# Four bands for the score products, two-expert routed tiles and a reordered schedule in a fused attention and mixture-of-experts block

**Trace summary.** How to read it: one execution, slowest core, us unless ns; L and a number is a source line. 1 busy time by engine, 2 the same in 40 slices (tenths; PEclk the granted TensorE clock), 3 DMA queues, 4 the chain that set the end, 5 groups by cost and what they waited for, 6 DMA issues and landing times.

```text
span 660.6 us, 11099 instructions
## 1 busy us (share of the span) xinstructions
PE 617.9 (94%) x3570; PEld 340.8 (52%) x3570; DVE 486.2 (74%) x1017; ACT 411.1 (62%) x820; POOL 237.3 (36%) x306
## 2 busy tenths in 40 slices
PE   7799989979978899999999999999999999999893
PEld 6465444534434355555555555555555555554342
DVE  7978958666846677877878787777877787777373
ACT  4632446645636466776767766776777766766571
POOL 7840055564754412223322233332323333223011
PEclk9655979997979889999999999999999999999797
DMA  6982311230112331325134522425133613103620
GB/s 192 190 134 90 95 51 51 77 107 30 38 62 64 98 97 49 105 79 177 45 103 120 145 82 83 112 95 153 52 105 90 174 50 103 57 18 114 188 80 17
DMA packets 54561, 62.26 MB, mean 94 GB/s; under 512 B 6856, under 2 KB 38600, under 8 KB 54504
## 3 DMA queue, kind: packets, MB, share of 16 engines
q1 hardware_dynamic: 49640, 51.68, 28.9%
q0 software_dynamic: 4544, 9.35, 4.4%
q10 hardware_dynamic: 320, 0.52, 0.3%
HBM read 27.50 MB, written 16.59 MB: 67 GB/s over the span
## 4 chain that ended last, share of the span: by engine, by line
PE 79%; DVE 8%; ACT 3%; issue 3%; another core or an unknown queue 3%; DMA 1%; POOL 1%; ACTq 0%; SPq 0%; DVEq 0%; POOLq 0%
PE O L1061 18%; PE ST L1049 17%; PE F L1095 16%; PE S L1030 8%; PE F L1107 8%; DVE rowmax L787 3%; PE F L1079 2%; PE F L1001 2%; ACT probs L608 2%; PE F L1017 1%; PE F L977 1%; DVE hid L814 1%; PE ST L1030 1%; DVE hid L807 1%
## 5 line engine op out<-in xcount | busy, mean ns | idle before, releaser
L787 DVE TENSOR_REDUCE rowmax<-S 128x1 f32<-128x512 f32 x490 | 316.0, 685 | 90.9 <-PE S L1030 65.6
L608 ACT ACTIVATE probs<-ST 128x512 f32<-128x512 f32 x490 | 266.3, 596 | 102.3 <-PE ST L1049 75.8
L1030 PE MATMUL S<-kop,qop 62*128 62x512 f32 x490 | 203.5, 492 | 5.7 <-DMA kop<-kparts 3.0
L1049 PE MATMUL ST<-qop,kop 64*128 64x512 f32 x490 | 191.7, 469 | 18.3 <-ACT probs L608 13.6
L1049 PEld LDWEIGHTS ST<-qop,kop 64*128 64x128 f32 x490 | 77.7, 193 | 118.9 <-ACT probs L608 65.2
L1061 PE MATMUL O<-probs,vop 128*32 128x512 f32 x1024 | 131.9, 635 | 0.0
L439 POOL DMA_INDIRECT yt<-ysb,xst x78 | 78.4, 1005 | 130.7 <-DMA yt<-ysb,xst 118.2
L1030 PEld LDWEIGHTS S<-kop,qop 62*128 62x128 f32 x490 | 82.2, 197 | 17.5 <-DVE rowmax L787 13.5
L1095 PE MATMUL F<-xsT,wrt_all 128*128 128x256 f32 x312 | 88.2, 405 | 0.0
L428 POOL DMA_INDIRECT xs<-xn,slot_i x64 | 62.2, 972 | 50.3 <-DVE rowmax L787 36.5
L1095 PEld LDWEIGHTS F<-xsT,wrt_all 128*128 128x128 f32 x312 | 52.8, 189 | 31.5 <-issue 27.4
(11 more groups left out here) (144 smaller groups left out, 572.2 us busy)
## 6 DMA issues: line engine op xcount, KB each, us to landing
wrt_all<-in_wexp SPq DMA_DIRECT2D x39, 384.0 KB
qop<-qparts SPq DMA_DIRECT2D x64, 128.0 KB
kop<-kparts SPq DMA_DIRECT2D x60, 128.0 KB
xs<-xst SPq DMA_DIRECT2D x13, 387.0 KB, 4.9
xst<-xs SPq DMA_DIRECT2D x39, 129.0 KB
base<-in_x SPq DMA_DIRECT2D x8, 256.0 KB, 4.6
qop<-yt SPq DMA_DIRECT2D x8, 256.0 KB, 4.8
kop<-yt SPq DMA_DIRECT2D x8, 256.0 KB, 5.0
```

The lines of the kernel that those rows point to most:

```text
L608: A(probs[:, n % NP, :], st_bank(n)[:, :], ACT.Exp, scale=SCALE).then_inc(s_p, 1)
L787: V.reduce_max(rowmax[hf][:, 1 - k % 2, q // 2 % HC, (2 * q + k // 2) % QT:(2 * q + k // 2) % QT + 1], s_bank(n)[:, :], AX).then_inc(s_mx, 1)
L1030: mm(s_bank(n)[:, :], qop[b % 2][at:at + TERMS, c, t * P:(t + 1) * P], kop[b % 2][at:at + TERMS, c, :], start=True, stop=True, tile_positi ...
L1049: mm(st_bank(n)[:, :], kop[b % 2][at:at + BAND, c, t * P:(t + 1) * P], qop[b % 2][at:at + BAND, c, :], start=True, stop=True, tile_positio ...
```

**Starting point.**

| what | before |
| --- | --- |
| time, median of 3 runs (lowest to highest) | 659.65 us (659.58 to 660.91) |
| time of the profiled execution | 662.38 us |
| its span | 660.6 us |
| busy: PE / DVE / ACT / POOL | 617.9 / 486.2 / 411.1 / 237.3 us |
| instructions | 11099 |
| mean granted TensorE clock | 0.924 |
| share of the last chain: PE / DVE / ACT | 79% / 8% / 3% |

**Computes.**

```python
def attn(x):                     # x: layer-normed, 8 x 512 x 128
    qs = (x @ Wq.T).reshape(b, s, 8, 2, 8)
    ks = (x @ Wk.T).reshape(b, s, 8, 2, 8)
    vs = (x @ Wv.T).reshape(b, s, 8, 16)
    atts = softmax(einsum('bqhif,bkhif->ibhqk', qs, ks_) * 8 ** -0.5)
    o = einsum('bhqk,bkhe->bqhe', atts[0] - diff_weight * atts[1], vs)
    rms = rsqrt(mean(o * o, (-2, -1)) + eps)
    return ((o * rms * norm_w).reshape(b, s, e) @ Wo.T + bo) * (1 - diff_weight)

def ffn(x):                      # 4096 tokens, hidden width 256
    gates = sigmoid(x @ Wg); vals, idx = top_k(gates, 2); w = vals / sum(vals), by expert
    shared = silu(x @ Ws1) * (x @ Ws3) @ Ws2
    routed = sum over e of w[e] * (silu(x @ We1[e]) * (x @ We3[e]) @ We2[e])
    return (shared + routed) / 3

out = x + attn(layernorm(x)) + ffn(layernorm(x))
```

**Change tried.** The bands of the score products are 32 partitions high instead of 64, four instead of two, and hold only the parts that are used, so nothing has to be zeroed. The row maxima no longer ride in the second product: a separate product of two rows adds them into the same bank (`subtract_max`). TensorE issues two score blocks at a time: two for the exponential, two for the maxima, two subtractions. Routed tokens are padded to pieces of 128 instead of 256; a tile of 256 tokens holds two pieces, each with an expert and a weight load of its own, which makes 36 routed tiles instead of 39. The routing steps run a few slots later, the gate products run in two groups of four sequences, all shared tiles run by slot 34, and the gathering and combining, the last unpacking and the last store are in a new order.

```diff
-    PARTS, BAND, STEP = 2, 64, 8
-    TERMS = BAND - PARTS
-    COLS = HM // 2
+    PARTS, BAND, BANDS = 2, 32, 4
+    STEP = PARTS * PARTS
+    COLS = HM // BANDS
     HC = COLS // 2
...
-    RT_TILES = BATCH * SEQ * TOPK // TOK + E - 1
+    PIECES = BATCH * SEQ * TOPK // P + E
+    RT_TILES = PIECES * P // TOK
     TILES = SH_TILES + RT_TILES
     ROWS = RT_TILES * TOK
-    CMAX = BATCH * SEQ // TOK
+    CMAX = BATCH * SEQ // P
...
-    RT_AT = [36 + 2 * r for r in range(RT_TILES)]
-    SH_AT = [0, 2, 4, 6, 8, 10, 12, 14, 18, 22, 26, 30, 34, 116, 122, 126]
+    RT_AT = [38 + 2 * r for r in range(RT_TILES)]
+    SH_AT = [0, 2] + list(range(8, 36, 2))
     TILE_AT = sorted(SH_AT + RT_AT)
     LOAD_Y0 = RT_AT[-1] + 5
-    COMBINE_AT = [LOAD_Y0 + 2 + b for b in range(BATCH - 1)] + [SLOTS]
+    COMBINE_AT = [SLOTS - LEAD + b for b in range(BATCH)]
     NORM_AT = [None, None] + [x - 13 for x in range(2, BATCH)]
+    Z_AT = [-7, -3]
     PREFIX_AT = 4
-    SCAT0 = 7
-    FILLS, FILL_ROWS, FILL_EARLY = 13, 6, 6
+    SCAT0 = 9
+    FILLS, FILL_ROWS, FILL_EARLY = 12, 6, 6
...
-    q_places, k_places = ((0, 4), (1, 5)), ((0, 1), (4, 5))
+    q_places, k_places = ((0, 1), (2, 3)), ((0, 2), (1, 3))
...
+    def weigh_at(slot):
+        even = slot + 2 - slot % 2
+        if slot % 2 == 0 or even >= SLOTS or tile_at(even) is not None:
+            return even, 1
+        return (even, 3) if even % 4 == 0 else (even + 1, 1)
...
+        def y_rows(b):
+            if b < BATCH // 2:
+                at = TOPK * SEQ * b
+                flat = xn[:, :, :].rearrange("p i d -> p (i d)")[:, at:at + TOPK * SEQ]
+                return flat.rearrange("p (k t d) -> p k t d", k=TOPK, d=D)
+            op = (qop[0] if b < BATCH - 2 else kop[0])[:, b % 2 * TOPK:b % 2 * TOPK + TOPK, :]
+            return op.bitcast(f32).rearrange("p k (t d) -> p k t d", d=D)
...
-            return S[n % 2] if n >= 4 * LEAD or n % 4 < 2 else ST[n % 2]
+            return S[n % 2] if n >= 4 * LEAD else (S[0], S[1], ST[0], ST[1], O)[n % 5]
...
             def lay_m(n):
-                par, hf = n // 2 % 2, n % 2
+                hf = n % 2
                 sp.wait_ge(s_mc, n + 1)
-                for h in range(2):
-                    at, src = h * BAND + TERMS, h * PARTS * HC
-                    sp.dma_start(qop[par][at:at + PARTS, HC * hf:HC * hf + HC, :].bitcast(f32),
-                                 mrows[n % 2][src:src + PARTS * HC, :]).then_inc(s_ml[hf], 16)
+                if n >= 2:
+                    sp.wait_ge(s_st, 32 * (n - 1))
+                for a in range(PARTS):
+                    src = a * BANDS * HC
+                    sp.dma_start(mop[a::BAND, HC * hf:HC * hf + HC, :].bitcast(f32),
+                                 mrows[n % 2][src:src + BANDS * HC, :]).then_inc(s_ml[hf], 16)
...
-                e = sp.value_load(jidx[0:1, r:r + 1], min_val=0, max_val=E - 1)
                 if r >= NW:
                     sp.wait_ge(s_y, tile_of(r - NW) + 1)
-                sp.dma_start(wrt[r % NW][:, :], wexp[bass.ds(e, 1), :, :].rearrange("e p f -> (e p) f")).then_inc(s_wl[r % NW], 16)
+                for i in range(2):
+                    e = sp.value_load(jidx[0:1, 2 * r + i:2 * r + i + 1], min_val=0, max_val=E - 1)
+                    sp.dma_start(wrt[2 * (r % NW) + i][:, :], wexp[bass.ds(e, 1), :, :].rearrange("e p f -> (e p) f")).then_inc(s_wl[r % NW], 16)
                 if r == 0:
                     sp.wait_ge(s_sc, 16 * TOPK * NT)
                 if r >= NX:
                     sp.wait_ge(s_ys[1], 16 * (r - NX + 1))
-                sp.dma_start(xst[r % NX][:, :, :], xs[TOK * r:TOK * r + TOK, :].rearrange("(p s) d -> p s d", s=2)).then_inc(s_xl[r % NX], 16)
+                sp.dma_start(xst[r % NX][:, :, :], xs[TOK * r:TOK * r + TOK, :].rearrange("(s p) d -> p s d", p=P)).then_inc(s_xl[r % NX], 16)
...
+            def store_last(h):
+                n, t0 = BATCH - 1, 2 * h
+                sp.wait_ge(s_pd, QT * n + t0 + 2)
+                sp.dma_start(out[n, P * t0:P * t0 + 2 * P].rearrange("(t p) d -> p t d", p=P),
+                             base[:, QT * n + t0:QT * n + t0 + 2, :]).then_inc(s_out, 16)
...
-                if LOAD_Y0 <= slot < LOAD_Y0 + BATCH // 2:
-                    load_y(2 * (slot - LOAD_Y0))
-                    load_y(2 * (slot - LOAD_Y0) + 1)
+                if LOAD_Y0 <= slot < LOAD_Y0 + BATCH:
+                    load_y(slot - LOAD_Y0)
...
-            G.memset(qop[0][:, :, :].bitcast(f32), 0.0).then_inc(s_pads, 1)
+            G.memset(ones_r[:, :].bitcast(f32), 1.0).then_inc(s_ones, 1)
+            G.memset(wg[:, :], 0.0).then_inc(s_wg0, 1)
...
-            G.memset(qop[1][:, :, :].bitcast(f32), 0.0).then_inc(s_pads, 1)
-            G.memset(kop[1][:, :, :].bitcast(f32), 0.0).then_inc(s_pads, 1)
...
+            def unpack_last():
+                n, b, g = GROUPS * BATCH - 1, BATCH - 1, GROUPS - 1
+                inv = o_inv[n % 2]
...
-            V.memset(kop[0][:, :, :].bitcast(f32), 0.0).then_inc(s_pads, 1)
-            V.memset(oT[0][0:PARTS, :], 1.0).then_inc(s_ones, 1)
...
-            def do_z(b):
-                bank = O if b < 2 else claim(1, s_eg, b)
-                pe.wait_ge(s_xTc, b + 1)
+            def do_z(g):
+                bank = claim(1, s_zc, g + 1)
+                pe.wait_ge(s_xTc, 4 * (g + 1))
+                for j in range(4):
+                    last = mm(bank[VW * j:VW * (j + 1), :], wg[:, :], xT[:, 4 * g + j, :], start=True, stop=True, tile_position=(0, VW * j))
+                last.then_inc(s_z, 1)
+
+            def turn_z(g):
+                bank = claim(1, s_eg, g + 1)
+                pe.wait_ge(s_zc, g + 1)
                 for t in range(QT):
-                    at = (QT * (b if b < 2 else 0) + t) * E
-                    last = mm(bank[:, at:at + E], xT[:, b, t * P:(t + 1) * P], wg[:, :], start=True, stop=True)
-                last.then_inc(s_z, 1)
+                    last = tr(bank[:, t * P:(t + 1) * P], nT[:, t * P:(t + 1) * P], ident[:, :])
+                last.then_inc(s_zt, 1)
...
-                elif n >= 4:
+                elif n >= 4 * LEAD:
                     pe.wait_ge(s_mx, n - 3)
-                c, t, at = q // 2, (2 * q + k // 2) % QT, (1 - k % 2) * BAND
-                mm(s_bank(n)[:, :], qop[b % 2][at:at + TERMS, c, t * P:(t + 1) * P], kop[b % 2][at:at + TERMS, c, :],
+                elif n >= 5:
+                    pe.wait_ge(s_mx, n - 4)
+                c, t, at = q // QT, q % QT, (k + 2) % BANDS * BAND
+                mm(s_bank(n)[:, :], qop[b % 2][at:at + BAND, c, t * P:(t + 1) * P], kop[b % 2][at:at + BAND, c, :],
...
-                c, t, at = 2 * (q // 4) + k // 2, q % 4, k % 2 * BAND
+                c, t, at = q // QT, q % QT, k * BAND
                 mm(st_bank(n)[:, :], kop[b % 2][at:at + BAND, c, t * P:(t + 1) * P], qop[b % 2][at:at + BAND, c, :],
-                   start=True, stop=True, tile_position=(at, 0)).then_inc(s_st, 1)
+                   start=True, stop=False, tile_position=(at, 0))
+
+            def subtract_max(slot, k):
+                n, c, at = 4 * slot + k, slot % QUADS // QT, k * BAND
+                mm(st_bank(n)[:, :], ones_r[at:at + PARTS, :], mop[at:at + PARTS, c, :],
+                   start=False, stop=True, tile_position=(at, 0)).then_inc(s_st, 1)
 
...
-                    last = mm(bank[:, c * TOK:(c + 1) * TOK], weights(j)[:, at:at + P], tokens(j), start=True, stop=True)
+                    if routed(j) is None:
+                        last = mm(bank[:, c * TOK:(c + 1) * TOK], wsh[:, at:at + P], tokens(j), start=True, stop=True)
+                    else:
+                        for i in range(2):
+                            last = mm(bank[:, c * TOK + i * P:c * TOK + (i + 1) * P], weights(j, i)[:, at:at + P],
+                                      tokens(j)[:, i * P:(i + 1) * P], start=True, stop=True)
                 last.then_inc((s_h1, s_h3)[side], 1)
...
-            keep_busy(80)
+            keep_busy(115)
...
-                    if 0 <= slot < SLOTS:
-                        score_exp(slot, k)
-                    if slot + LEAD < SLOTS:
-                        score_max(slot + LEAD, k)
+                    if slot < 0 and k == 0:
+                        for i in range(4):
+                            score_max(slot + LEAD, i)
+                    if slot >= 0 and k % 2 == 1:
+                        for i in (k - 1, k):
+                            if slot < SLOTS:
+                                score_exp(slot, i)
+                        for i in (k - 1, k):
+                            if slot + LEAD < SLOTS:
+                                score_max(slot + LEAD, i)
+                        for i in (k - 1, k):
+                            if slot < SLOTS:
+                                subtract_max(slot, i)
+                    for i in (slot - 2, slot - 1):
+                        if 0 <= i < SLOTS and weigh_at(i) == (slot, k):
```

(129 more changed lines are left out.)

34 lines of the change are left out of this document (11 added, 23 removed).

**Outcome.** Run time went up by 1.8%.

| what | before | after |
| --- | --- | --- |
| time, median of 10 runs (lowest to highest) | 660.65 us (659.38 to 663.63) | 677.47 us (666.63 to 680.77) |
| ratio to before, with its 95% interval | | 1.0175 (1.0129 to 1.0222) |
| time of the profiled execution / its span | 662.38 / 660.6 us | 679.48 / 677.5 us |
| busy: PE / DVE / ACT / POOL | 617.9 / 486.2 / 411.1 / 237.3 us | 643.3 / 481.1 / 412.1 / 219.4 us |
| mean granted TensorE clock | 0.924 | 0.879 |

The change makes the kernel slower. The ratio, 1.75%, counts only the four runs of the changed kernel within 1.5% of its fastest, the fast state, while the medians of all ten runs differ by 2.5%. The runs of the changed kernel scatter more than those of before, and they scatter with the clock: the one of 666.63 us had a mean granted clock of 0.901, the one of 680.77 us had 0.876.

The account below looks back on a forecast made before the run. The prediction took TensorE to bound the kernel in mid-run, with savings at the two ends: 659.65 - 8 - 15 - 5 + 5 = about 637 us. The range was 608 to 666 us.

Parts of the forecast that it names:

- A block of scores stays near 0.7 us: Mid-run, 256 score blocks: four products on four bands as one wave plus two subtractions stay near 0.7 us, from 0.67.
- a third wave: If four narrow bands do not run at once, 256 blocks each gain 0.24 us: 61 us, near 695 us; chance of slower 0.20.
- Tiles with two experts cost TensorE the same, and the doubled weight loads hide: Routed tiles: four logical products of 128 columns take 1.12 us, two 256-column halves 1.13 us; doubled weight loads should hide.
- 8 us off ahead of the first exponential: At the start: the 3.47 us memset goes and eight gate products become two groups, saving an estimated 8 us.
- 15 us off in the last slots, 5 us off behind: At the end: no tile after slot 109 and spread combining save 15 us, plus 5 us after the last slot.
- 5 us given back by three more early tiles and by waits: Early slots take three shared tiles, and score blocks wait for ScalarE and VectorE: some 5 us given back.

**Why the prediction was wrong.**

Forecast were 637 us, between 608 and 666, and faster; measured were 677.47 us instead of 660.65 us. The main cause: in the last 16 of the 128 slots, where no tile of the experts is left, TensorE's granted clock falls to the lower of its two levels with the new products that subtract the maxima over two rows only. These slots took 66.9 us at a mean clock of 0.55, against 59.7 us at 0.94 before. Shown by one edit: with the same products over 32 rows, 30 of them zeros, they took 47.5 us at a clock of 1.00, and the kernel took 647.83 us (0.9837 of before). Between the forecast of 23 us gained and the 16.9 us lost by the profiles lie 39.9 us, and 22.2 of them are in these slots. The 19.4 us that the edit took off there are more than the 16.8 us by which the changed kernel is slower. The profile has another loss, 13.1 us in slots 0 to 40, also at a lower clock; what lowered it there is open.

- **A block of scores stays near 0.7 us.** This held: six products took 0.67 us, as four did, and the 72 slots in mid-run, where the clock is at 1.00 in both kernels, took 325.9 us against 324.3 us. The rival that was feared, a third wave of products of 0.24 us in each block, did not come. The Trainium skill says, in "TensorE: Matmul & The Clock Gate", Part 3, that products on different row strips run at once; this trace agrees, since the four products on four bands and the two that follow fit in those 0.67 us.
- **Tiles with two experts cost TensorE the same, and the doubled weight loads hide.** This held: 1.16 us for a product up against 1.13 us, and from 250 to 550 us, where DMA is busy for more of the time (a share of 0.48 instead of 0.35 in slots 40 to 112), the list of waits names none of TensorE for a transfer.
- **8 us off ahead of the first exponential.** 4.4 us came in the profile, 4.7 and 6.2 us in the profiles of two kernels with the same start. The 3.47 us of the memset did not count: 115 warm-up products instead of 80 now hold TensorE until 11.26 us, and the first score product starts at 21.93 us instead of 21.48 us.
- **15 us off in the last slots, 5 us off behind.** Here the forecast failed. Slots 112 to 128 took 66.9 us instead of 59.7 us and the end 12.5 us instead of 13.1 us. At the full clock the new order of the end gives most of what was forecast for the slots: with the 32-row subtraction the two stretches took 47.5 and 12.0 us, so 12.2 of the 15 us came in the slots, but only 1.1 of the 5 us behind them. Six small products behind each pair of scores in the last slots, which only add work, shortened the stretch to 55.7 us at a clock of 1.00. The step that failed is a silent one, that a product costs TensorE the same time before and after: the sum priced products at the full level and had no term for the clock. Eight passes of weighing, which the change left alone, took 1.94 us in these slots instead of 1.07 us.
- **5 us given back by three more early tiles and by waits.** Slots 0 to 40 lost 13.1 us. The tiles are not shown to be the reason: moving three tiles from the last slots to slots 20 to 28 in the kernel before left slots 4 to 40 at 179.1 us instead of 181.0 us. The granted clock was lower, 0.65 instead of 0.80 in slots 0 to 4 and 0.87 instead of 0.90 in slots 4 to 40. With the 32-row subtraction, at 0.87 and 0.91, slots 0 to 40 took 203.2 us, against 202.8 us before and 215.9 us with the change. So the loss goes with the clock here too, but that the two-row products lowered it is not shown: the changed kernel with small products in its last slots only, the same program up to slot 110, took 208.5 us.

A rival by which the kernel could turn slower was named, the third wave, but it was the wrong one. A row that should have warned stood in the trace of before. In its first scores ahead, TensorE was busy 23.48 of 25 us at a clock of 0.52 (windows of all engines):

```profile
45.00:70.00 25.00, 23.48 (x80) 14.97 (x79) 20.88 (x38) 6.86 (x15) 0.00 (x0) 0.52 0.27 80
```

There TensorE did score products over 62 rows, transposes and small gate products, and from 63 us on two products up of a shared tile, which took 2.00 us each by the chain of waits against 1.13 us for one in mid-run. So neither a busy TensorE nor a full-height tile was a guarantee of the full clock. The Trainium skill, in "TensorE: Matmul & The Clock Gate", section "Why this matters for your kernels", advises to keep TensorE busy without longer idle gaps against the lower level. By that rule the last slots should have kept the full level in the changed kernel, where the longest wait of TensorE ahead of the fall is 0.72 us, sooner than with the 32-row subtraction, where one wait lasted 1.62 us. The trace disagrees: a mean clock of 0.55 against 1.00. The measurement decides; being busy was not enough here. The busy shares, 64.90 of 66.9 us against 42.86 of 47.5 us, are each taken at the level that was granted, and the lower level lengthens the products. The wait of 1.62 us in TensorE's timeline with the 32-row subtraction:

```profile
603.28 0.60 PE L1034 MATMUL F<-ident,mparts 128*16 128x128 f32 x4 [1.62 <-DVE mparts L823]
```

What stays open: why products over two rows let the clock fall, and why it rose and fell where it did in slots 0 to 40, where the same program differs from run to run (the first four slots took 28.6 us in one profile and 25.1 us in another). For the 32-row subtraction only one of the two shorter executions was profiled; where the other two spent 7 us more is not known.

**What to carry to other kernels.**

Price a product by its columns only where the clock is known. A narrow product can cost the same time and still cost the clock, so look at the granted clock stage by stage, above all where dense work runs out. If a small product is needed often, try it over the full height of its band with rows of zeros: here a block took 0.67 us with two rows and 0.66 us with 32, and the median fell by 29.6 us, of which the profiles show 19.4 us in the last 16 slots. And when a stage slows down though nobody has more to do, put cheap work in before taking real work out: here the stretch shortened by 11.2 us with 186 products added, while its mean clock rose from 0.55 to 1.00.

**What the runs showed of the hardware.**

- Four products of 512 columns on four bands of 32 rows and two subtractions behind them took 0.67 us, as long as four products on two bands of 64.
- TensorE ran at the lower level for most of 67 us while it was busy for 97% of them (64.90 of 66.9 us), with products over 2, 32 and 128 rows and waits of at most 0.72 us ahead of the fall. The same sequence with 32 rows in place of 2 ran at the full level throughout these slots, across a wait of 1.62 us, and zeros in these rows did not stand in the way.
- Bands of 64 without shared tiles beside them kept a mean clock of 0.93 over the same slots; there the lower level showed behind a wait of 3.19 us for the rows of maxima, where 16 passes of weighing took 3.64 us, against 1.92 us in mid-run.
- One program took 215.9 us and 208.5 us for the same 40 slots in two executions, at mean clocks of 0.65 and 0.87 against 0.76 and 0.90.
